# Where the two halves of the value product and the carried work stand in an attention slot

## The edit

The second half of the value product moves from behind the fourth head's scores to behind the first half, which stays behind the second head's scores. All carried work of a slot, and the rare branch `row_maxima` with it, moves to behind the fourth head's scores; the special place in slots after a gelu is gone. No instruction is added or taken away.

```diff
-                where = 1 if s > 0 and any(it[0] == "gelu" for it in kind[0][s - 1]) else 2
                 for hh in range(GH):
                     n = GH * s + hh
                     ...
                     last.then_inc(s_full, 1)
-                    if hh % 2 and (s > 0 or not starts(b, 0)):
+                    if hh == 1 and (s > 0 or not starts(b, 0)):
                         before = (b, s - 1) if s > 0 else (b - 1, SLOTS - 1)
-                        if hh == 1:
-                            pv_waits(*before)
-                        pv_half(*before, hh // 2)
-                    if hh == where:
+                        pv_waits(*before)
+                        pv_half(*before, 0)
+                        pv_half(*before, 1)
+                    if hh == GH - 1:
                         if j == 0 and g + 1 < NG:
                             row_maxima(b, g + 1, before_b + units_before(kind, s))
                         carried()
```

## The program it belongs to

```python
def attention(x):                       # x = layernorm(h), h = projection[idx]
    q, k, v = split_heads(x @ W_qkv + b_qkv)
    sim = -(q_row_2 - 2.0 * (q @ k.T) + k_col_2) / denom     # per head
    return merge_heads(softmax(sim) @ v) @ W_proj + b_proj
def bitlinear(x, W, b):
    Wq = clip(round(W / w_scale), -1, 1) * w_scale
    xq = clip(round(x * 127 / x_scale), -128, 127) * x_scale / 127
    return xq @ Wq.T + b
h = h + attention(layernorm(h))
h = h + bitlinear(gelu(bitlinear(layernorm(h), W1, b1)), W2, b2)
```

## Baseline

| | |
|---|---|
| median of 3 runs | 964.76 us (964.71 to 965.39) |
| profiled execution, first to last instruction | 959.6 us |
| TensorE matmul busy | 756.8 us (79%) |
| ScalarE busy | 580.3 us (60%) |
| VectorE busy | 529.0 us (55%) |
| exponentials (L638), 512 | 501.1 us busy, 249.2 us idle just before them |
| scores (L576) | 278.1 us busy, 77.2 us idle just before them |
| value products (L515) | 276.3 us busy, 4.7 us idle just before them |
| mean granted TensorE clock | 0.923 of full speed |

### Its profile

One profiled execution on the slowest core, in us unless ns is written; L12 is line 12 of the kernel. 1 busy time (PEld: TensorE's weight loads), 2 busy tenths in 40 slices (PEclk: granted clock), 3 DMA queues, 4 the chain that ended last, 5 costly groups with the idle time before them and its releaser, 6 DMA issues.

```text
span 959.6 us, 12838 instructions
## 1 busy us (share of the span) xinstructions
PE 756.8 (79%) x4230; PEld 263.4 (27%) x4308; DVE 529.0 (55%) x1186; ACT 580.3 (60%) x586; POOL 225.3 (23%) x190
## 2 busy tenths in 40 slices
PE   0841998999969899888799988989949889783364
PEld 0420322232223323232233323333113223222132
DVE  6687333535424675757545775757014673522895
ACT  0000768879944687777565688687936778870132
POOL 4323302201217142002144321011142001023210
PEclk9985999999989999999899999999989989896675
DMA  4107722333352434005524151024561220021001
GB/s 132 44 2 183 206 49 48 79 77 70 80 96 79 83 83 79 12 14 110 142 73 97 37 125 33 1 48 91 142 120 23 41 40 12 16 83 36 1 0 45
DMA packets 38162, 65.57 MB, mean 68 GB/s; under 512 B 12352, under 2 KB 14144, under 8 KB 37568
## 3 DMA queue, kind: packets, MB, share of 16 engines
q1 hardware_dynamic: 33536, 54.06, 26.1%
q0 software_dynamic: 3456, 9.44, 3.5%
q10 hardware_dynamic: 1088, 1.05, 0.4%
HBM read 43.03 MB, written 17.04 MB: 63 GB/s over the span
## 4 chain that ended last, share of the span: by engine, by line
PE 47%; DVE 15%; ACT 12%; issue 9%; DMA 5%; POOL 3%; SPq 3%; ACTq 0%; DVEq 0%; POOLq 0%
PE s_ps L576 17%; PE o_ps L515 16%; ACT probs L638 7%; PE m_ps L448 4%; PE m_ps L477 3%; DVE hid L1162 2%; DMA sums<-o_sb 2%; DVE sg L1121 2%; ACT hid L623 2%; PE m_ps L507 2%; DVE hid L1125 1%; PE m_ps L492 1%; DMA h<-in_L_tok_projection,idx_f 1%; ACT o_sb L652 1%; PE m_ps L500 1%
## 5 line engine op out<-in xcount | busy, mean ns | idle before, releaser
L638 ACT ACTIVATE probs<-s_ps 128x1024 f32<-128x1024 f32 x512 | 501.1, 1023 | 249.2 <-PE s_ps L576 247.8
L576 PE MATMUL s_ps<-qh,kh 128*128 128x512 bf16 x951 | 278.1, 390 | 77.2 <-DMA qh<-parts_dram 32.6
L515 PE MATMUL o_ps<-probs,vs 128*32 128x512 f32 x2048 | 276.3, 612 | 4.7 <-ACT o_sb L652 4.0
L576 PEld LDWEIGHTS s_ps<-qh,kh 128*128 128x128 bf16 x1024 | 72.5, 98 | 353.3 <-ACT probs L638 213.0
L515 PEld LDWEIGHTS o_ps<-probs,vs 128*32 128x32 f32 x2048 | 41.0, 108 | 117.7 <-issue 116.4
L876 POOL TENSOR_TENSOR o_sb<-o_sb,o_div 128x1024 f32<-128x1024 f32 x16 | 37.8, 2363 | 151.1 <-DMA o_div<-inv_dram 151.1
L1002 DVE TENSOR_SCALAR qk<-m_ps,bqk 128x512 f32<-128x512 f32 x32 | 23.8, 750 | 74.3 <-PE m_ps L448 74.3
L863 POOL TENSOR_TENSOR h<-h,b_row 128x256 f32<-128x256 f32 x32 | 23.3, 728 | 176.1 <-DVE xq L1126 176.1
L1162 DVE SCALAR_TENSOR_TENSOR hid<-m_ps,sx,b_row 128x512 f32<-128x512 f32 x64 | 45.5, 746 | 34.0 <-PE m_ps L492 33.3
L448 PE MATMUL m_ps<-xT,wqkv 128*128 128x512 f32 x128 | 60.1, 614 | 1.3 <-DVE xT L991 0.8
L838 POOL TENSOR_TENSOR work<-work 128x1024 bf16<-128x1024 f32 x16 | 34.7, 2171 | 106.7 <-DVE work L1067 106.7
(11 more groups left out here) (124 smaller groups left out, 743.1 us busy)
## 6 DMA issues: line engine op xcount, KB each, us to landing
parts_dram<-work SPq DMA_DIRECT2D x48, 256.0 KB
qh<-parts_dram SPq DMA_DIRECT2D x96, 128.0 KB, 7.1
kh<-parts_dram SPq DMA_DIRECT2D x16, 384.0 KB, 4.8
kh<-parts_dram SPq DMA_DIRECT2D x16, 256.0 KB, 5.5
o_div<-inv_dram SPq DMA_DIRECT2D x64, 64.0 KB, 2.5
attn<-o_sb SPq DMA_DIRECT2D x64, 64.0 KB, 2.3
out_h<-h SPq DMA_DIRECT2D x4, 1024.0 KB, 6.0
kh<-parts_dram SPq DMA_DIRECT2D x16, 128.0 KB, 5.8
```

Source lines behind the costliest of these rows:

```text
L515: last = nc.tensor.matmul(o_ps[32 * hh:32 * hh + 32, half, :], vs[g % 2][:, j, hh, :], probs[:, s % 2, hh, half * HALF:(half + 1) * HALF], ...
L576: last = nc.tensor.matmul(s_ps[:, n % 2, half, :], kh[g % 2][:, hh, j * P:(j + 1) * P], qh[g % 2][:, hh, half * HALF:(half + 1) * HALF], s ...
L638: nc.scalar.activation(probs[:, s % 2, hh, :], s_ps[:, n % 2, :, :].rearrange("p a n -> p (a n)"), ACT.Exp).then_inc(exp_done, 1)
```

## Expected

It took TensorE and ScalarE to work almost in balance where the change acts. Empty slots +31 us, partly filled +6, gelus +2, VectorE waits -8 gave about +30 us: 995 us, range 974 to 1011.

## On the chip

Slower: a run takes 1.4% more time than it did.

The changed kernel takes 976.07 us (median of 5 runs, 975.27 to 980.25) against 964.76 us before: 11.3 us slower by the medians, and a ratio over all the runs of 1.014 with a 95% interval of 1.012 to 1.0159. The profiled execution itself took 980.25 us, the slowest of the five; its span is 978.5 us, 18.9 us over the span before.

The account below looks back on a forecast made before the run.

Parts of the forecast that it names:

- the slots without carried work: Empty attention slots: +1.2 us each; about 26 remain after those ahead of waits, 31 us in all.
- the gelus: TensorE's 6.10 us wait after a gelu: what moves into and out of such waits nets +2 us.
- strongest way to the other side: DMA and VectorE waits absorb all lost time, scores issued ahead shorten each: about 955 us; faster by over 0.2%: 0.05.
- the sum: Chain of an empty slot: scores 0.5, halves 2.0, scores 0.5, exponentials 1.95, hand-overs about 0.4: near 5.4 us.
- What the waits absorb: Last round's first eight empty slots, before a 22.33 us wait, and each middle round's first two lose nothing.
- Slots with carried work: Partly filled slots add perhaps 6 us; those with over 1.5 us of carried work lose nothing.
- the slot with one up-projection: A slot with 0.86 us of carried work, 4.8 us in all, loses about 0.6 us.
- What waits for VectorE give back: Carried work waiting for VectorE no longer blocks the fourth head or second half: some 8 us back.

## Looking back

### Why the prediction was wrong in size, and right in direction by luck

The main cause of the 11.3 us: in the two middle rounds, in the slots that follow a gelu, the carried work no longer stands in TensorE's wait for ScalarE. The twelve slots around the four gelus take 21.0 us more in the trace. With the carried work put back behind the second head's scores in the slots that follow a gelu, and everything else of the change kept, the kernel took 952.25 instead of 976.07 us.

So the direction was luck. The forecast of +30 us rested on the slots without carried work (+31 us) and held the gelus at +2 us. In that kernel of 952.25 us the slots without carried work still lose 25.6 us, and yet it is 12.1 us faster than the kernel before. That is close to what the forecast had as its strongest way to the other side (the waits absorb all of the lost time, about 955 us); to any gain in time it gave a chance of 0.05.

**Slots without carried work: +1.2 us each forecast, +0.86 measured.** The mechanism was right. Two halves back to back keep TensorE from the third head's scores while ScalarE runs out of tiles, and behind the fourth head TensorE waits for banks. TensorE after:

```profile
...
713.40 0.60 PE L574 MATMUL s_ps<-qh,kh 128*128 128x512 bf16 x2 [0.31 <-ACT probs L636]
713.94 1.92 PE L515 MATMUL o_ps<-probs,vs 128*32 128x512 f32 x16
715.79 1.04 PE L574 MATMUL s_ps<-qh,kh 128*128 128x512 bf16 x4
...
```

From one exponential that waits for TensorE to the next, 711.41 to 716.44 us, the chain is two exponentials and a hand-over (1.99 us, to 713.40), the scores of one head (0.54), the two halves (1.85) and the next scores with their hand-over (0.65): 5.03 us, where the sum had 5.35. Two terms were too large: the halves by 0.15 us (2.0 in the sum), the scores and hand-overs, which the sum had at 1.4 us, by about 0.16. The 38 such slots in the table lose 26.8 us, 0.70 each on average.

**What the waits absorb: the step that failed most.** The forecast was that the empty slots ahead of two waits lose nothing (eight in the last round, two in each middle round) and that about 26 others cost 31 us; by its own counts (15, 6, 6 and 14 empty slots) 29 others remained, by the tables, with 13 in the last round, 28. In the traces the two waits gave back 23.9 of the 26.8 us. With the halves split again in the empty slots alone, those slots won back 25.5 us, both waits returned, and the kernel took 969.72 us, only 6.4 us less than the changed kernel. One wait is in slot 2 of the second round. It took up the whole first round's loss (10.9 us in its 15 empty slots), which the forecast had counted in full: it put only the two slots directly ahead of that wait under it, not the round before. In the third round slot 2 has no such wait (6.40 us before, 6.62 after). The chain behind it goes over DMA queued by SyncE: the softmax sums are fetched behind the staging of keys and queries (their loads `kh<-parts_dram` and `qh<-parts_dram`), VectorE waits for them, and TensorE waits for VectorE's copy of `xT`. The kernel before:

```profile
...
267.68 0.61 SPq L690 DMA_DIRECT2D sums<-o_sb  x1
276.15 0.35 DVE L1186 RECIPROCAL sums<-sums 128x32 f32<-128x32 f32 x1 [10.88 <-DMA sums<-o_sb]
...
277.10 1.97 PE L441 MATMUL m_ps<-ident,xn 128*128 128x128 f32 x8 [8.65 <-DVE xT L991]
...
```

After:

```profile
...
269.96 0.62 SPq L688 DMA_DIRECT2D sums<-o_sb  x1
...
273.80 0.35 DVE L1184 RECIPROCAL sums<-sums 128x32 f32<-128x32 f32 x1 [1.00 <-DMA sums<-o_sb]
...
279.23 1.25 PE L441 MATMUL m_ps<-ident,xn 128*128 128x128 f32 x8 [0.35 <-DVE xT L989]
...
```

From issue to use the sums took 8.5 us before and 3.8 us after. Attention came 7.6 us later to the second round, while SyncE issued the staging at nearly the same time (262.39 us against 262.09), so that the wait for it ended sooner after attention arrived, and slot 3 starts at 281.03 us instead of 281.75. That the queue set the 8.5 us is read from this order; no run moved the fetch alone.

The other wait, in slot 8 of the last round, did more than absorb. It shrank by 14.5 us, although the eight slots ahead of it lost only 6.8. The projection there waits for the gather of the next tokens' rows. The kernel before:

```profile
...
700.56 1.28 SPq L678 DMA_DIRECT2D kh<-parts_dram  x3
...
```

```profile
...
703.74 0.95 POOL L808 DMA_INDIRECT h<-in_L_tok_projection,idx_f  x1 [0.30 <-issue]
713.73 4.49 POOL L856 TENSOR_TENSOR h<-h,bp 128x2048 f32<-128x2048 f32 x1 [9.04 <-DMA h<-in_L_tok_projection,idx_f]
...
```

```profile
718.80 8.15 PE L477 MATMUL m_ps<-wp,attn 128*128 128x256 f32 x24 [13.04 <-DVE h L1133]
...
```

After:

```profile
...
731.95 1.28 SPq L676 DMA_DIRECT2D kh<-parts_dram  x3
...
```

```profile
...
729.49 0.95 POOL L806 DMA_INDIRECT h<-in_L_tok_projection,idx_f  x1 [0.30 <-issue]
732.28 4.77 POOL L854 TENSOR_TENSOR h<-h,bp 128x2048 f32<-128x2048 f32 x1 [1.84 <-DMA h<-in_L_tok_projection,idx_f]
...
```

```profile
...
739.00 6.61 PE L477 MATMUL m_ps<-wp,attn 128*128 128x256 f32 x24 [0.32 <-DVE h L1131]
...
```

The staging of the next keys and queries starts at the end of slot 7 (1.4 to 1.5 us ahead of slot 8's first exponential in all five traces). Before, that fell into the gather, which landed about 10 us after its last issue; after, the slower slots pushed the staging behind the gather's last issue, and it landed within 2.8 us. With the halves split again in the empty slots, the staging fell into the gather again (709.80 us, last gather issue 713.72), which landed 10.7 us after that issue, and the wait returned. The two other kernels fit: with the old place put back behind the gelus, the staging came 1.6 us behind the last issue and the gather landed within 2.9 us; with the carried work alone moved, it fell into the gather, which took 8.8 us. The Trainium skill ("DMA: Bandwidth & Descriptors", "Issuing engines are not separate DMA queues") says that DMAs of all issuing engines run on the same 16 DMA engines and interleave; the landing times agree, though no run moved the staging alone. The 24 matmuls behind the shorter idle time took 6.61 instead of 8.15 us.

**Slots with carried work: a loss of about 6 us forecast, a gain of 7.9 us measured over 70 slots.** The forecast priced only idle time. Even the slot with one up-projection, forecast at +0.6 us, went only from 4.80 to 5.00 us (slot 22 of the last round). A slot with one q or k unit takes 5.41 instead of 5.65 us. TensorE before, by start times 116.88 to 122.53:

```profile
...
116.88 1.06 PE L515 MATMUL o_ps<-probs,vs 128*32 128x512 f32 x8
117.88 0.60 PE L576 MATMUL s_ps<-qh,kh 128*128 128x512 bf16 x2
118.32 1.88 PE L448 MATMUL m_ps<-xT,wqkv 128*128 128x512 f32 x4
120.04 0.59 PE L576 MATMUL s_ps<-qh,kh 128*128 128x512 bf16 x2
120.56 1.06 PE L515 MATMUL o_ps<-probs,vs 128*32 128x512 f32 x8
121.56 1.04 PE L576 MATMUL s_ps<-qh,kh 128*128 128x512 bf16 x4
122.53 1.06 PE L515 MATMUL o_ps<-probs,vs 128*32 128x512 f32 x7
```

After, 115.74 to 121.15:

```profile
...
115.74 1.92 PE L515 MATMUL o_ps<-probs,vs 128*32 128x512 f32 x16
117.60 1.04 PE L574 MATMUL s_ps<-qh,kh 128*128 128x512 bf16 x4
118.47 1.88 PE L448 MATMUL m_ps<-xT,wqkv 128*128 128x512 f32 x4
120.19 1.03 PE L574 MATMUL s_ps<-qh,kh 128*128 128x512 bf16 x4
121.15 1.06 PE L515 MATMUL o_ps<-probs,vs 128*32 128x512 f32 x8
```

Same work, two changes of kind fewer in a slot: the halves together take 1.86 us instead of 2 x 1.00, the four heads' scores 1.83 instead of 1.93. That the changes of kind cost this time is read from these rows; no run varied them alone.

**The gelus: +2 us forecast, +20.3 us measured** (21.0 in the middle rounds, -0.7 in the last). The step summed what moves into TensorE's wait and what moves out of it, and no more. It missed three things, whose shares the runs do not separate. The carried work in the first of these slots holds 16 matmuls of the v projection, 3.7 us at full clock, far more than the half (1.0 us) that moved into the wait in its stead. VectorE's share waits for it in order, so that the quantising of the gelu tiles starts late and holds up TensorE again in the next slot. And behind the longer idle time the clock is lower. The views by stretch of slots 19 and 20 in both middle rounds (us; busy us of TensorE matmul, weight load, VectorE, ScalarE, GpSimd; granted clock; DMA), before and after:

```profile
...
385.38:395.39 10.01, 7.99 (x50) 2.38 (x52) 8.05 (x22) 7.71 (x8) 0.73 (x1) 1.00 0.08 15
591.20:601.20 10.00, 7.98 (x50) 2.38 (x52) 8.04 (x22) 7.70 (x8) 0.72 (x1) 1.00 0.09 16
...
```

```profile
...
386.02:401.00 14.98, 12.01 (x62) 6.23 (x62) 8.18 (x19) 7.75 (x8) 0.72 (x1) 0.89 0.10 18
605.11:621.46 16.35, 13.37 (x62) 7.21 (x62) 8.18 (x19) 7.75 (x8) 0.72 (x1) 0.79 0.09 15
...
```

The stretch takes 15.0 and 16.4 us instead of 10.0 (before, the v projection had run ahead of it), and part of it runs at 1.2 instead of 2.4 GHz: the granted clock falls from 1.00 to 0.89 and 0.79 behind an idle time of 5.08 us, and behind that the four score matmuls take 1.95 us instead of 1.04 and the 16 of the v projection 4.28 and 5.65 us instead of 3.72. The Trainium skill ("TensorE: Matmul & The Clock Gate", Part 1) has the gate choose between these two levels by how busy TensorE has been; the rows agree.

**What waits for VectorE give back: 8 us forecast, nothing found.** By the view of waits, TensorE's waits for VectorE in the feed-forward's transposes (L500) and up-projection (L492) grew, from 2.6 and 1.8 to 7.0 and 4.4 us. With the old place put back behind the gelus they are 1.7 and 1.8 us, so the growth belongs to the slots after a gelu; even there no 8 us came back from these waits.

Added up from the traces: empty slots less what the two waits gave back +2.9 us, filled slots -7.9, gelus +20.3, together 15.2 before rounding; with the loop's turn 18.8, which is nearly the difference of the two spans (18.9). The medians show 11.3, since the profiled execution after was the slowest of its five. The forecast of +30 had 28 us too much for empty slots, 14 too much for filled ones and 18 too little for gelus, and it took off 8 us that nothing gave back.

### What to carry to other kernels

A special case in the order of a queue, such as an earlier place for filler work behind a long operation of another engine, should be priced in its own slots before it is dropped: count all the filler that stands there, the engine that must follow it in order, and the clock behind the idle time. Sum lost time from one wait to the next, not over the kernel; ahead of a wait on DMA a slower stage may cost nothing, and it may even shorten the wait when it moves a transfer out of another one's way. Orders of the same matmuls can differ in time also by how often they change kind.

### What the runs showed that was not expected

With the old place kept behind gelus and the rest of the change in, the kernel takes 952.25 us, 1.2% less than before, although the 38 slots without carried work are 0.67 us slower each on average (25.6 / 38): the waits in slot 2 of the second round and slot 8 of the last take that up (-24.2 us) and the slots with carried work gain 9.6 us. A fetch of the small sums took from 3.8 to 8.5 us from issue to use in slot 2, apparently by what was queued ahead of it. The turn of the loop, where TensorE pauses 5.6 to 9.8 us for nothing that the profile shows, varied by about 4 us between traces; its cause stays open.
